# Second attention and routed feed-forward, one 128-token tile at a time

### Which function is being tuned?

```python
x = x + _L0_xattn_ref(_layernorm(x), ctx_1024, ...)
x = x + _L0_ffn_ref(_layernorm(x), ...)
x = x + _L1_xattn_ref(ctx_1024, _layernorm(x), mask, ...)   # second attention
x = x + _L1_ffn_ref(_layernorm(x), ...)                     # routed feed-forward

# _L1_xattn_ref: 8 heads of 64, keys are the masked context and the latents
q, k = l2norm(q) * q_scale, l2norm(k) * k_scale
attn = softmax(einsum('bhid,bhjd->bhij', q, k) * 8.0)
return layer_norm(einsum('bhij,bhjd->bhid', attn, v) ... @ Wo)

# _L1_ffn_ref: 32 experts of 64, 4 groups of 8, then 6 experts per token
scores = sigmoid(xf @ gate_weight.T)
sfc = scores + bias; keep the 4 best groups, then the 6 best experts
combine = scores of those, divided by their sum, times 2.5
out = sum_e combine[:, e] * (silu(xf @ gu_e[:I].T) * (xf @ gu_e[I:].T)) @ dn_e.T
      + the shared expert
```

### What does the change do?

- An attention item is now one token tile and a pair of heads: 17 items again, in the order context; tile 0 with own keys (4); tile 1 with own keys (3); tile 0 with other keys (4); tile 1 with own keys (1); tile 1 with other keys (4).
- A product of the similarities has 128 columns instead of 256, and there are twice as many. An own item has four exponentials of 128x128 (a scale for each head and key tile); an other item has one of 128x512, since the other keys are multiplied by their inverse norm (new step k_unit, on VectorE) before they are split and turned.
- Output product, norms, routing and planes are steps of a tile (t0, t1), in 9 steps of two planes each (the last of one). Gate and up products have 128 columns. GpSimd multiplies gate and up in the first 13 of 18 steps, VectorE in the last 5. The sigmoid is an exponential on ScalarE with an addition and a reciprocal on VectorE.
- The down product has the gated plane as its weights everywhere and gives rows directly.
- 4 idle products instead of 16 after the attention.

```diff
-ITEMS = [("ctx", 0, 0)] + [("own", h, kp) for kp in range(KT // 2) for h in range(H1)]
+AHEAD = 3
+ITEMS = ([("ctx", 0, 0)] + [("own", 0, pair) for pair in range(PAIRS)] + [("own", 1, pair) for pair in range(AHEAD)]
+         + [("other", 0, pair) for pair in range(PAIRS)] + [("own", 1, pair) for pair in range(AHEAD, PAIRS)]
+         + [("other", 1, pair) for pair in range(PAIRS)])
...
-SPINS = [12, 4, 3, 4, 3, 6, 5, 2, 16]
+BY_POOL = [True] * 13 + [False] * 5
+SPINS = [12, 4, 3, 4, 3, 6, 5, 2, 4]
...
-    late.wo_first late.attn/18 late.wo set.spin/8 late.no_norm late.z_norm late.z_turn
-    late.route late.pick/0 late.gate_up/0 late.pick/1 late.gate_up/1 late.gate_up/2 late.gate_up/3 late.pick/2
+    late.attn/8 set.split/10 late.attn/9 late.attn/10 set.split/11 late.attn/11 late.attn/12 set.split/12 t0.wo/0 late.attn/13
+    late.attn/14 late.attn/15 t0.wo/1 t0.stats t0.pow/1 late.attn/16 late.attn/17 t0.no_norm t0.pow/2
+    late.attn/18 t0.z_norm t0.z_turn t1.wo/0 set.spin/8 t1.turn t0.route t0.sigmoid t1.wo/1 t0.pick/0
+    t0.gate_up/0 t0.gated/0 t1.stats t0.gate_up/1 t0.gated/1 t1.pow/1 t0.gate_up/2 t0.gated/2 t0.pick/1 t1.no_norm
+    t0.gate_up/3 t0.gated/3 t1.pow/2 t0.gate_up/4 t0.gated/4 t0.pick/2 t1.z_norm t0.pick/3 t0.gate_up/5 t0.gated/5 t1.z_turn
...
+    t0.weigh/0 t1.sigmoid t0.weigh/1 t1.gate_up/0 t1.gated/0 t1.pick/0 t0.down/0 t0.weigh/2 t0.down/1 t0.weigh/3 t1.gate_up/1 t1.gated/1
...
 def late(step):   # TensorE, similarities of an item
-                                at = tile(2 * kp + j)
-                                mm(dst, kA[:, h, at], qT[:, h, :], start=True, stop=False)
-                                last = mm(dst, kA[:, h, at], qB[:, h, :], start=False, stop=True)
+                                hd, first = 2 * h + j, 0 if kind == "own" else NT
+                                for i in range(2):
+                                    keys = kA[:, hd, tile(first + i)]
+                                    mm(dst[:, tile(i)], keys, qT[:, hd, tile(t)], start=True, stop=False)
+                                    last = mm(dst[:, tile(i)], keys, qB[:, hd, tile(t)], start=False, stop=True)
...
 # ScalarE, exponentials of an item
-                            for j in range(2):
-                                hf, t = divmod(2 * kp + j, NT)
-                                last = nc.scalar.activation(both(pr[:, k % SLOTS, :], j), both(SIM[SIM_BANK[k]], j), ACT.Exp,
-                                                            bias=shift[:, :], scale=rnk[:, hf, t, hd:hd + 1])
+                            for c in range(2 * NT):
+                                i, j = divmod(c, NT)
+                                last = nc.scalar.activation(
+                                    pr[:, k % SLOTS, c * P:(c + 1) * P], src[:, c * P:(c + 1) * P], ACT.Exp, bias=shift[:, :],
+                                    scale=rnk[:, OWN, j, 2 * hd + i:2 * hd + i + 1])
+                            last.then_inc(exp_done, 1)
+                        else:
+                            nc.scalar.activation(pr[:, k % SLOTS, :], src, ACT.Exp, bias=shift[:, :], scale=scale)\
+                                .then_inc(exp_done, 1)
...
 # VectorE, other keys
+                elif name == "k_unit":
+                    dve.wait_ge(k_scaled[h], k + 1)
+                    dve.wait_ge(rnk_ready[h], k + 1)
+                    v.tensor_tensor(heads(kf[:, k, :]), heads(kf[:, k, :]),
+                                    rnk[:, h, k, :].unsqueeze(2).broadcast_to([P, H1, D1]), ALU.mult).then_inc(k_unit, 1)
...
 # TensorE, planes of a tile
-                    mm3(one(GATE_PS[k % 2]), [plane16(0, k, s) for s in range(2)], z).then_inc(g_psum, 1)
+                    for c, p in enumerate(planes(m)):
+                        last = mm3(GATE_PS[i % 2][:, tile(c)], [plane16(0, p, s) for s in range(2)], z)
+                    last.then_inc(g_psum, 1)
...
+                    for c, p in enumerate(planes(m)):
+                        last = mm(FFN_PS[t][:, 0:P], fu(t, m)[:, tile(c)], W("downT", p) if p < EP else W("sh_downT"),
+                                  start=(p == 0), stop=(p == EP - 1))
...
 # VectorE, routing of a tile
+                    dve.wait_ge(sig_ready, t + 1)
+                    then(v.tensor_scalar(scor[:, t, :], scor[:, t, :], 1.0, None, ALU.add))
+                    then(v.reciprocal(scor[:, t, :], scor[:, t, :]))
```

More of the change, by code:

```diff
@@ L82 @@
 SPLIT = SLAB_E[:1] + SLAB_K
-ITEMS = [("ctx", 0, 0)] + [("own", h, kp) for kp in range(KT // 2) for h in range(H1)]
-FIRST_ITEMS = 1 + H1
+AHEAD = 3
+ITEMS = ([("ctx", 0, 0)] + [("own", 0, pair) for pair in range(PAIRS)] + [("own", 1, pair) for pair in range(AHEAD)]
+         + [("other", 0, pair) for pair in range(PAIRS)] + [("own", 1, pair) for pair in range(AHEAD, PAIRS)]
+         + [("other", 1, pair) for pair in range(PAIRS)])
+FIRST_ITEMS = ITEMS.index(("other", 0, 0))
 LAG = 2
-OF_GROUP = [[n for n, i in enumerate(ITEMS) if i[0] == "own" and i[1] // HG == g] for g in range(GROUPS)]
-GROUP_START, GROUP_END = [z[0] for z in OF_GROUP], [z[-1] for z in OF_GROUP]
+ENDS = [(t, g) for t in range(NT) for g in range(GROUPS)]
+END_ITEM = [ITEMS.index(("other", t, (g + 1) * PAIRS // GROUPS - 1)) for t, g in ENDS]
 DV = D1 + 1
@@ L144, in steps @@
         k = tuple(int(z) for z in k)
-        of = {"own": OWN, "other": OTHER, "late": LATE, "set": SETUP}[stream]
+        of = {"own": OWN, "other": OTHER, "late": LATE, "set": SETUP, "t0": TILES[0], "t1": TILES[1]}[stream]
         out.append((of, (name, *k) if k or of == SETUP else name))
@@ L635, in values @@
             def values(n):
-                kind, h, kp = ITEMS[n]
+                kind, t, pair = ITEMS[n]
                 if kind == "ctx":
                     return
-                g = h // HG
                 pe.wait_ge(exp_done, n + 1)
-                if n == GROUP_START[g]:
+                probs = pr[:, n % SLOTS, :]
+                first = 0 if kind == "own" else NT
+                g = 2 * pair // HG
+                to = PV[g][t]
+                if kind == "own" and 2 * pair % HG == 0:
@@ L643, in values @@
                     if g == 1:
                         pe.wait_ge(split_ready[OTHER], 2)
[L646 to L651, removed]
+                    mm(to[:, 0:HG * DV], pc[:, g * SH + t * P:g * SH + (t + 1) * P],
+                       vc[:, g * HG:(g + 1) * HG, :].rearrange("p h d -> p (h d)"), start=True, stop=False)
@@ L652, in values @@
+                for i in range(2):
+                    h = 2 * pair + i
                     for j in range(2):
-                        last = mm(PV[g][t][:, h % HG * DV:(h % HG + 1) * DV], both(pr[:, n % SLOTS, :], j)[:, tile(t)],
-                                  vt[:, 2 * kp + j, h, :], start=False, stop=(n == GROUP_END[g] and j == 1))
+                        last = mm(to[:, h % HG * DV:(h % HG + 1) * DV], probs[:, tile(2 * i + j)], vt[:, first + j, h, :],
+                                  start=False, stop=(n in END_ITEM and i == j == 1))
@@ L655, in values @@
                 last.then_inc(pv_done, 1)
[L657 to L675, removed]
+            def turn_end(e):
+                t, g = ENDS[e]
+                if e > 0:
+                    pe.wait_ge(aT_ready, e)
+                pe.wait_ge(arow_ready, e + 1)
+                for q in range(PAIRS // GROUPS):
+                    at = (g * PAIRS // GROUPS + q) * P
+                    last = nc.tensor.transpose(both(OUT_TURN, e)[:, tile(q)], arow[:, t, at:at + P], ident)
+                last.then_inc(aT_psum, 1)
@@ new lines, in late @@
+                                for i in range(2):
+                                    keys = kA[:, hd, tile(first + i)]
+                                    mm(dst[:, tile(i)], keys, qT[:, hd, tile(t)], start=True, stop=False)
+                                    last = mm(dst[:, tile(i)], keys, qB[:, hd, tile(t)], start=False, stop=True)
+                        last.then_inc(sim_psum, 1)
+                    if k - LAG - 1 in END_ITEM:
+                        turn_end(END_ITEM.index(k - LAG - 1))
@@ new lines, in tile_step @@
+            def tile_step(t, step):
+                name, m = step if isinstance(step, tuple) else (step, 0)
+                i = t * STEPS + m
+                if name == "turn" and t == NT - 1:
+                    turn_end(len(ENDS) - 1)
+                elif name == "wo":
+                    if t == m == 0:
+                        pe.wait_ge(slab_in[IN_D], 16)
+                    pe.wait_ge(aT_ready, t * GROUPS + m + 1)
+                    n = PAIRS // GROUPS
+                    for q in range(m * n, (m + 1) * n):
+                        last = mm(WO_PS[t][:, 0:P], aT[:, q, tile(t)], W("Wo", q), start=(q == 0), stop=(q == PAIRS - 1))
+                    if m == GROUPS - 1:
+                        last.then_inc(wo_psum, 1)
@@ L718, in late @@
                 elif name == "z_turn":
[L719 to L722, removed]
```

(138 more changed lines are left out.)

281 lines of the change are left out of this document (105 added, 176 removed).

### What does the profiler show before the change?

One profiled execution on the slowest core, in us unless ns is written; L12 is line 12 of the kernel. 1 busy time (PEld: TensorE's weight loads), 2 busy tenths in 40 slices (PEclk: granted clock), 3 DMA queues, 4 the chain that ended last, 5 costly groups with the idle time before them and its releaser, 6 DMA issues.

```text
span 144.4 us, 2424 instructions; the slowest of 8 cores (142.4 to 144.4 us)
## 1 busy us (share of the span) xinstructions
PE 120.9 (84%) x846; PEld 90.0 (62%) x846; DVE 89.0 (62%) x290; ACT 71.4 (49%) x147; POOL 64.3 (45%) x89
## 2 busy tenths in 40 slices
PE   6968699668885977959569899999998868899993
PEld 2434445556653956845456688989996355688663
DVE  1579959774689598976998329021304659566651
ACT  3021223645441244756696779977775058833210
POOL 8624505689949326563729204885110306800000
PEclk9999879999999999999999999999999999999999
DMA  5899799700000000000000000000000000000001
GB/s 141 189 334 325 245 338 267 276 0 0 2 0 1 5 0 0 2 2 5 0 0 0 0 0 5 0 0 0 5 0 0 0 0 5 0 2 2 0 0 36
DMA packets 2236, 7.89 MB, mean 55 GB/s; under 512 B 560, under 2 KB 1248, under 8 KB 1840
## 3 DMA queue, kind: packets, MB, share of 16 engines
q1 hardware_dynamic: 1888, 7.64, 16.9%
q10 hardware_dynamic: 336, 0.10, 0.3%
HBM read 7.61 MB, written 0.13 MB: 54 GB/s over the span
## 4 chain that ended last, share of the span: by engine, by line
PE 43%; DVE 30%; ACT 7%; issue 7%; POOL 5%; DMA 5%; SPq 1%; DVEq 0%; POOLq 0%
PE PS L653 9%; DMA s_RW<-rows 5%; PE PS L522 4%; DVE s_X L1292 4%; PE PS L757 4%; DVE s_stat L1183 3%; DVE s_nrm L1198 3%; PE PS L455 3%; PE PS L457 3%; PE PS L456 2%; PE PS L707 2%; PE PS L708 2%; POOL s_rstd L1008 2%; DVE s_mv L1190 2%; PE PS L673 1%
## 5 line engine op out<-in xcount | busy, mean ns | idle before, releaser
L1008 POOL TENSOR_TENSOR s_rstd<-s_ve,s_mhalf 128x2 f32<-128x2 f32 x14 | 10.0, 712 | 21.2 <-DVE s_ve L1193 20.9
L907 ACT ACTIVATE s_pr<-PS,s_shift,s_rnk 128x256 f32<-128x256 f32 x32 | 16.2, 562 | 4.0 <-PE PS L708 3.9
L468 PE MATMUL PS<-s_idle_src 128*128 128x512 f16 x55 | 15.9, 435 | 1.2 <-DVE s_idle_src L1073 1.2
L653 PEld LDWEIGHTS PS<-s_vt,s_pr 128*128 128x128 f32 x128 | 15.8, 191 | 1.0 <-issue 0.2
L653 PE MATMUL PS<-s_vt,s_pr 128*128 128x65 f32 x128 | 16.4, 271 | 0.0
L1023 POOL TENSOR_TENSOR s_nnk<-s_ssk,s_mhalf 128x8 f32<-128x8 f32 x4 | 6.9, 1724 | 11.8 <-DVE s_ssk L1320 11.7
L843 ACT ACTIVATE s_er<-PS,s_slab 128x256 f32<-128x256 f32 x16 | 7.4, 470 | 7.9 <-PE PS L457 7.9
L468 PEld LDWEIGHTS PS<-s_idle_src 128*128 128x128 f16 x55 | 5.7, 108 | 8.1 <-issue 3.4
L930 ACT ACTIVATE s_er<-PS 128x256 f32<-128x256 f32 x17 | 6.5, 384 | 7.6 <-PE PS L457 6.6
L1002 POOL TENSOR_TENSOR s_gbuf<-s_gbuf 128x512 f16<-128x512 f32 (+1 forms) x9 | 9.9, 1105 | 0.7
L455 PE MATMUL PS<-s_xh,s_gbuf 128*128 128x256 f16 x34 | 9.3, 274 | 0.6 <-ACT s_er L930 0.4
(11 more groups left out here) (251 smaller groups left out, 315.2 us busy)
## 6 DMA issues: line engine op xcount, KB each, us to landing
s_gbuf<-slab SPq DMA_DIRECT2D x1, 2176.0 KB, 18.7
s_slab<-slab SPq DMA_DIRECT2D x1, 1360.0 KB, 21.6
s_slab<-slab SPq DMA_DIRECT2D x1, 1024.0 KB, 13.1
s_slab<-slab SPq DMA_DIRECT2D x1, 768.0 KB, 8.8
s_RW<-rows SPq DMA_DIRECT2D x1, 532.0 KB, 7.4
s_slab<-slab SPq DMA_DIRECT2D x1, 516.0 KB, 10.3
s_slab<-slab SPq DMA_DIRECT2D x1, 404.0 KB, 4.4
s_X<-x SPq DMA_DIRECT2D x2, 128.0 KB, 3.8
```

The costliest lines, as they stand in the source:

```text
L468: mm(to, idle_src[:, 0:P], idle_src[:, :], start=True, stop=True)
L653: last = mm(PV[g][t][:, h % HG * DV:(h % HG + 1) * DV], both(pr[:, n % SLOTS, :], j)[:, tile(t)], vt[:, 2 * kp + j, h, :], start=False, st ...
L907: last = nc.scalar.activation(both(pr[:, k % SLOTS, :], j), both(SIM[SIM_BANK[k]], j), ACT.Exp, bias=shift[:, :], scale=rnk[:, hf, t, hd:h ...
L1008: g.tensor_tensor(rstd[:, s, :], ve[:, s, :], mhalf[:, 0:NT], ALU.pow).then_inc(rstd_ready[s], 1)
```

### What were the times without the change?

| what | value |
|---|---|
| time, median of 3 runs | 146.69 us (146.21 to 147.54) |
| the profiled execution's own time | 146.48 us |
| its span on the slowest core (core 4) | 144.4 us |
| busy over the span | TensorE 120.9, VectorE 89.0, ScalarE 71.4, GpSimd 64.3 us |
| 80 to 90 us: TensorE, ScalarE, VectorE busy | 9.43, 8.77, 5.00 us |
| 100 to 110 us: TensorE, ScalarE, VectorE busy | 9.57, 6.18, 2.44 us |
| 110 to 120 us: TensorE, ScalarE, VectorE busy | 7.87, 4.94, 5.74 us |
| 130 to 144.4 us: TensorE, ScalarE, VectorE busy | 11.72, 2.31, 7.34 us |
| starts of the value products of four items in a row | 96.76, 98.03, 99.41, 100.69 us |
| gate and up products, 128x256 fp16 | 0.11 us each in a row |
| sixteen 128x128 fp16 transposes in a row | 0.89 us |
| GpSimd's power over the keys' norms, 128x8 | 1.72 us each |

### Did it help?

Slower: a run takes 9.5% more time than it did.

The changed kernel takes 160.88 us (median of 4 runs, 159.52 to 161.86) against 146.63 us before (median of 4); the ratio is 1.0955, with a 95% interval of 1.0836 to 1.1073. It is slower by about 14 us, where 5.5 us less had been forecast. The profiled execution took 160.92 us. Disturbed runs are left out of every ratio, so a ratio can differ from that of the two medians beside it.

A forecast was written before the change was run, and what follows sets the result against it. VectorE was taken to bound the end: 25 us plus 3 ahead, 28 against 35.8, about 8 won; less 2.5 charged for a dearer attention leaves 5.5. Forecast 141.2 us, range 137.0 to 145.5.

The forecast's parts named there:

- TensorE's later work keeps its size: TensorE after the attention: its work stays equal, as 128 columns cost about half of 256 (0.06 against 0.11 us).
- Tile 0's norms leave the end, and about 3 us of 9.2 stay: Between denominators and plane products: tile 0's other keys end about 6.5 us early, so about 3 of 9.2 us stay.
- One reading beside it: Kernel before, after the denominators: for about nine of the 35.8 us TensorE was said to have only idle products.
- VectorE then bounds the end: After the denominators: VectorE's 25 us plus 3 ahead, without further stalls, make 28 against 35.8 us, about 8 won.
- The sum by VectorE alone: Kernel's end: choices about 5.5 us each, weightings 6.7, gatings 2, tile 1's norms 2.5, addition and output 2.5; 25 us.
- I charge 2.5 us: Attention: 2.5 us dearer for four smaller exponentials per own item and inverse norms ahead of the other keys' turn.
- The way to a slower end: ScalarE delays other keys by 5 us and VectorE's queue holds tile 0's weightings another 4.5: 148.2 us; slower given 0.07.

### Why was the prediction wrong?

The main cause is TensorE's clock. The changed kernel, 160.88 us against 146.63, makes TensorE stand still at places where it did not before: 1.3 us ahead of the first item on other keys, 1.74 us ahead of tile 0's output product, 3.5 us ahead of the turn of tile 1's rows. The granted clock is half behind the first two, on five of the eight cores, for 3.4 and 10 us, and around the third, on all cores, for 6.8 us. With idle products put into these waits and nothing else changed, the ratio to the kernel before fell from 1.0955 to 1.047, and the falls at these waits were gone from all cores. For core 1, 14.7 us longer than the slowest core before (159.1 against 144.4), the account by stage is: falls 6.5 + 1.8 us, a longer attention at full clock 6.1 us, the part behind the attention at full clock 0.4 us. That is 14.8 us.

The forecast was 5.5 us less, so the miss is some 20 us. It has three parts: the clock, 8.3 us, which the prediction put at nothing; the end, where it took 8 us off and at full clock 0.4 us were added; and the attention, which took 3.6 us more than the 2.5 us charged. The clock is the largest part of the added time, but the gain that did not come is as large a part of the miss.

The Trainium skill, "TensorE: Matmul & The Clock Gate", section "What's actually happening", has the slow clock as the default and activity as what releases it. The trace agrees so far as the falls stand at idle stretches (1.31, 1.74 and 3.52 us on core 1) and are gone once these are filled.

*"TensorE's later work keeps its size."* The size in columns held: 128 columns cost 0.06 us at full clock. The step took full clock for granted, and this is where it failed: the same stretch of work took 9.6 us on core 4 at full clock and 14.4 us on core 1 at half. In the kernel before, TensorE's waits between 78 us and the last product are at most 1.13 us, with 16 idle products behind the attention. That its full clock hangs on these was not tried by taking them out.

*Tile 0's norms leave the end, and about 3 us of 9.2 stay.* Right, with 3.8 us for about 3. In the kernel with idle products in the attention's waits and tile 1's turn moved behind tile 0's planes, on a core at full clock, 3.8 us passed from the last denominators to the planes' first product (113.31 to 117.14 us) against 8.7 before (107.21 to 115.90). One reading beside it was off: in these nine microseconds of the kernel before TensorE has not only idle products, but is busy for 7.1 us, of which 3.6 are the sixteen idle products.

*"VectorE then bounds the end", 25 us behind that, 8 us won.* This step failed. In that same kernel, the planes' start to the output addition took 145.44 - 117.14 = 28.3 us, and 24.2 before (140.12 - 115.90), which took back 4.1 of the 4.9 us won. To the end of the span it is 30.6 us (147.7 - 117.1), where the sum was 25. With tile 1's turn where the change had put it, another 1.3 us came on top, since TensorE takes its steps in the order of the list. The sum by VectorE alone left out what stands between the engines. That stretch in the kernel with the turn moved, up to the end of tile 0's steps and behind them, and then as a whole in the kernel before:

```profile
117.10:126.00 8.90, 6.79 (x106) 5.93 (x105) 7.88 (x29) 6.17 (x19) 6.21 (x10) 1.00 0.01 3
126.00:145.50 19.50, 17.79 (x206) 16.32 (x205) 12.81 (x45) 8.23 (x22) 3.67 (x6) 1.00 0.02 5
```

```profile
115.90:140.20 24.30, 22.92 (x166) 17.27 (x166) 15.46 (x52) 10.65 (x29) 5.71 (x8) 1.00 0.01 2
```

VectorE is busy 7.88 of 8.90 us at first, but only 12.81 of 19.50 us behind that. TensorE is busy 24.6 us in all, 1.7 us more than before, and idle 3.8 us against 1.4. In the first part it waits for ScalarE, which waits for GpSimd:

```profile
118.68 0.25 POOL s_slab L1076
118.93 0.43 issue
119.36 0.57 POOL s_slab L1076
...
120.04 0.55 POOL s_rstd L1070
...
120.61 0.63 issue
121.25 0.72 POOL s_slab L1076
121.97 0.93 issue
```

GpSimd multiplies two planes in 0.72 us and also has tile 1's powers, and ScalarE may not refill a buffer before GpSimd has read it. Of the two loads of ScalarE's function tables around tile 1's sigmoid, 1.28 us each, the first is on the chain too (126.76 us), but of two later kernels that differ in nothing else, the one with neither took 32.8 us from the last denominators to the output and the one with both 32.7 us, each with a stretch at half clock in it. So a stage in which three engines wait for each other in a ring is not priced by the sum of the busiest. How the 4.1 us divide between GpSimd's pace, the two choices and the shared order was not isolated.

*"I charge 2.5 us" for a dearer attention.* The direction was right, the size 6.1 us at full clock (36.6 against 30.5 from the start of the other half's last layer norm to the last denominators). Runs that changed little at a time gave: tile 0's output product two items later, without the idle products ahead of it, 1.6 us; the old order of the other keys' steps, with six idle products fewer, 1.1 us; one exponential for an own item, 1.2 us before that order was mended and 1.7 us after. No gain came from leaving out the other keys' multiplication by their norm, to which the prediction gave a share. The last 1.7 us (32.2 against 30.5) were not isolated; nine items of about 1.3 us instead of eight now stand behind the other keys. The term was mis-sized because it counted durations of instructions and not their place: the list lets the second key tile's split wait for the first tile's turn and copy, and a row copy wait for four exponentials ahead of it on ScalarE.

*The way to a slower end.* It named a delay of the other keys by ScalarE's four exponentials, and VectorE's queue holding tile 0's weightings, together 148.2 us. The first happened, at 1.2 to 1.7 us and not 5; the second was not isolated. The clock was in no sentence.

### What carries over to other kernels?

When a reordering takes idle products out or lets TensorE wait at new places, look for each wait of over a microsecond that it makes and price the products behind it at half clock, not only the wait: here 1.3 and 1.74 us of waiting cost 6.5 us more on five cores of eight. This is a risk and not a certainty: a wait of 1.48 us at about 70 us, which both kernels have on all cores, brought no fall on any core before the change. In a list that every engine walks in order, price a step by what stands ahead of it on the engine that hands over, since a copy behind four exponentials cost TensorE 1.7 us though both instructions were cheap. Splitting an elementwise step into quarters does not quarter it: four exponentials of 128x128 in a row took 1.50 us, one of 128x512 (with one scale for all of it) took 0.69 us.

### What did the runs show of the hardware that was not expected?

The half clock can outlast its cause by far: behind the wait of 1.74 us core 1 stayed at 0.50 for about 10 us although TensorE was busy 10.82 of 11 us there, mostly with fp32 value products. The same wait, with the same work around it, brought the fall on five cores (0, 1, 5, 6, 7) and none on cores 2, 3 and 4; what tells them apart was not tried. A switch of ScalarE's table costs about 1.3 us here, from the copy ahead (ended 126.74 us) to the next function (128.05 us), on core 4 of the kernel with tile 1's turn moved:

```profile
126.46 0.28 ACT L801 ACTIVATE s_comb1T<-PS 64x128 f16<-64x128 f16 x1
126.76 1.28 ACT L945 ACT_TABLE_LOAD   x1
128.05 0.20 ACT L945 ACTIVATE s_scor<-PS 128x32 f32<-128x32 f32 x1
```

The Trainium skill, "ScalarE: Activation LUTs", section "What ACT_TABLE_LOAD costs", has the same 1283 ns for the load and a further 1380 ns of drain for every switch. The drain does not show here, and the measurement decides.
